# Attention with value sums over eight key tiles, a ring of three score banks and the projection among the maxima's banks

**Profile.** The page is one execution under the profiler, slowest core; times in us unless marked ns, Lnnn a source line. Parts: engine busy times, 40 slices in busy tenths (PEclk is TensorE's granted clock), DMA queues, the critical chain, the costliest instruction groups (busy, mean ns, idle before and its releaser), DMA issues. The chain is left out here.

```text
span 2879.4 us, 47965 instructions
## 1 busy us (share of the span) xinstructions
PE 2677.8 (93%) x12860; PEld 1499.6 (52%) x12860; DVE 1963.1 (68%) x2885; ACT 1902.2 (66%) x3324; POOL 472.4 (16%) x1164
## 2 busy tenths in 40 slices
PE   6999899998999988999889998899998999999978
PEld 3454465544655446554565545655455554565536
DVE  5786587855777467784767846787477884777725
ACT  3577656775567755777557775577755777557755
POOL 0122101321012310222102220023200223002220
PEclk8999999999999999999999999999999999999989
DMA  3000210012100121001210011100211002010001
GB/s 96 23 26 23 76 40 28 26 30 68 48 27 20 30 74 44 26 25 38 59 45 25 26 50 52 46 21 25 72 35 41 26 18 83 27 42 23 22 6 44
DMA packets 140936, 112.06 MB, mean 39 GB/s; under 512 B 9546, under 2 KB 135466, under 8 KB 140810
## 3 DMA queue, kind: packets, MB, share of 16 engines
q1 hardware_dynamic: 140810, 110.35, 13.3%
HBM read 51.60 MB, written 25.17 MB: 27 GB/s over the span
## 5 line engine op out<-in xcount | busy, mean ns | idle before, releaser
L551 DVE TENSOR_REDUCE MP<-PS 128x1 f32<-128x1024 f32 (+1 forms) x1024 | 1222.3, 1219 | 421.4 <-PE PS L833 419.0
L450 ACT ACTIVATE PE_<-PS 128x512 f32<-128x512 f32 x2048 | 1104.8, 594 | 409.2 <-PE PS L916 400.0
L916 PE MATMUL PS<-QA,KA 128*128 (+1 forms) x2048 | 732.4, 438 | 20.6 <-ACT PE_ L450 13.5
L833 PE MATMUL PS<-KA,QC 128*128 128x512 f32 (+1 forms) x2048 | 664.7, 431 | 19.0 <-issue 14.7
L916 PEld LDWEIGHTS PS<-QA,KA 128*128 128x128 f32 x2048 | 349.1, 190 | 553.1 <-ACT PE_ L450 464.1
L888 PE MATMUL PS<-PE_,V 128*32 128x512 f32 x4096 | 550.2, 609 | 0.1
L833 PEld LDWEIGHTS PS<-KA,QC 128*128 128x128 f32 x2048 | 378.2, 193 | 131.7 <-issue 45.3
L1014 PE MATMUL PS<-XNT,W 96*128 (+1 forms) x768 | 364.9, 628 | 19.9 <-issue 19.9
L325 POOL TENSOR_TENSOR TMP<-ST 128x4 f32<-128x4 f32 x192 | 35.9, 203 | 1922.4 <-DVE ST L582 1922.4
L1043 PE MATMUL PS<-W,T 128*128 128x192 f32 x1536 | 284.0, 339 | 39.3 <-DVE X L720 26.9
L1043 PEld LDWEIGHTS PS<-W,T 128*128 128x128 f32 x1536 | 265.4, 198 | 63.1 <-ACT T L487 56.1
(11 more groups left out here) (81 smaller groups left out, 1772.9 us busy)
## 6 DMA issues: line engine op xcount, KB each, us to landing
XL<-in_x SPq DMA_DIRECT2D x64, 384.0 KB, 3.7
XR<-in_x SPq DMA_DIRECT2D x64, 384.0 KB, 3.3
out_x<-X SPq DMA_DIRECT2D x64, 384.0 KB, 2.6
QC<-QA SPq DMA_DIRECT2D x208, 64.0 KB, 1.9
QA<-QA SPq DMA_DIRECT2D x64, 128.0 KB, 2.3
KA<-KA SPq DMA_DIRECT2D x64, 128.0 KB, 2.4
QC<-QA SPq DMA_DIRECT2D x8, 384.0 KB, 3.0
W<-in_fc SPq DMA_DIRECT2D x2, 288.0 KB
```

The source lines that it names most:

```text
L450: nc.scalar.activation(PE_[:, t % PS_SLOTS, :], PS[:, score_bank(j, t), :], ACT.Exp).then_inc(exp_done, 1)
L551: nc.vector.tensor_reduce(where, PS[:, bank:bank + 2, :], AX.XY, ALU.max).then_inc(max_done, 1)
L833: ins = nc.tensor.matmul(PS[:, bank + h, :], QC[:, slot * P:(slot + 1) * P], keys, start=True, stop=True)
L916: nc.tensor.matmul(PS[:, score_bank(j, t), :], KA[:, t * P:(t + 1) * P], QA[:, bass.ds(j * CH, CH)], start=True, stop=True).then_inc(s2_do ...
```

**Timings so far.**

- median of three runs: 2886.07 us
- lowest and highest run: 2877.88 and 2888.64 us
- span of the profiled execution: 2879.4 us
- TensorE busy: 2677.8 us, 93% of the span
- VectorE busy: 1963.1 us, 68%
- ScalarE busy: 1902.2 us, 66%
- GpSimd busy: 472.4 us, 16%
- queues of the data transfers: 13.5% of 16 engines' span

**Task.**

```python
def layer0(x):                       # per image, L = 4096 tokens
    q, k, v = x @ w_q, x @ w_k, x @ w_v          # 24 columns each
    attn = softmax(q @ k.T, axis=-1) @ v         # 4096 x 4096 scores, no scale
    return gamma * (attn @ w_o) + x
def layer1(x):
    xn = layernorm(x) * norm_w + norm_b
    # mean absolute gradients of xn's channel mean choose one of four scan directions
    # fc1 (192 -> 384), depthwise convolution of 3 along the scan, gelu, fc2 (384 -> 192)
    return x + block(scan(xn, direction))
```

**Change tried.** The value sums take eight key tiles at a time, in place of four, and the buffer of exponentials has sixteen places in place of eight. The score tiles go through banks 4, 5 and 7 in turn, in one order that also holds the maxima row and the two transposes. The output projection of a chunk is done in one piece into one of the two bank pairs of the units, and VectorE adds the residual to all four tiles at once. The products for the maxima read the queries from QA, without the copies in QC. The loop over the chunks is unrolled on all three engines.

```diff
+OCT = 8
+NO = NT // OCT
-PS_SLOTS = 8
+PS_SLOTS = 2 * OCT
+ROW_AFTER = 22
+NORM_AFTER = (20, 21, 22, 23)
+XN_AFTER = (27, 29)
+SUMS_AFTER = 2
+OUT_AFTER = 5
+RING = (4, 5, 7)
...
+def units_of(j):
+    return 4 * QT if j < NCH - 2 else 2 * QT if j == NCH - 2 else 0
+def ring_order():
+    order = []
+    for j in range(NCH):
+        for t in range(NT):
+            order.append(("score", j * NT + t))
+            if j < NCH - 1 and t == ROW_AFTER:
+                order.append(("row", j + 1))
+            if j >= 1 and t in XN_AFTER:
+                order.append(("xn", 2 * (j - 1) + XN_AFTER.index(t)))
+    return order
...
 # ScalarE
-            def attend(b, j, with_max, with_out):
+            def attend(b, j):
                 for t in range(NT):
-                    if t % WARM == 0:
-                        act.wait_ge(pv_done, b * (NCH * NQ) + j * NQ + (t // WARM + 1))
...
+                    n = j * NT + t
+                    if t % OCT == 0:
+                        act.wait_ge(pv_done, b * (NCH * NO) + (n // OCT + 1))
+                    act.wait_ge(s2_done, b * (NCH * NT) + (n + 1))
+                    nc.scalar.activation(PE_[:, t % PS_SLOTS, :], PS[:, ring_bank("score", n), :],
+                                         ACT.Exp).then_inc(exp_done, 1)
+                    if j < NCH - 1 and t == ROW_AFTER:
+                        maximum_row(b, j + 1, ring_bank("row", j + 1))
+                    if j >= 1:
+                        if t == SUMS_AFTER:
                             copy_sums(b, j - 1)
+                        if t in NORM_AFTER:
+                            normalise(b, j - 1, NORM_AFTER.index(t))
+                        if t in XN_AFTER:
+                            k = XN_AFTER.index(t)
+                            copy_xnt(b, j - 1, k, ring_bank("xn", 2 * (j - 1) + k))
...
 # VectorE
+            def add_layer0_pair(b, j):
...
+                dve.wait_ge(o_done, b * (2 * NCH) + j * 2 + 4)
+                bank = pair_bank("out", j)
+                ov = PS[:, bank:bank + 2, 0:2 * OW].rearrange("p h (t c) -> p h t c", c=OW)
+                nc.vector.reciprocal(RS[:, :, :], ov[:, :, :, C]).then_inc(rs_ready, 1)
...
+                for h in range(2):
+                    for t in range(2):
+                        ins = nc.vector.scalar_tensor_tensor(
+                            X1[:, j * TC + (2 * h + t), :], ov[:, h, t, 0:C], RS[:, h, t:t + 1], XR[:, 2 * h + t, :],
+                            ALU.mult, ALU.add)
+                    ins.then_inc(x1_ready, 1)
...
+            def attend(b, j):
+                def take(u):
+                    if u < units_of(j):
+                        unit = j * (4 * QT) + (AHEAD + u)
+                        take_max(b, unit, (u // QT + FIRST) % 4, u % QT, pair_bank("unit", unit))
+                for u in range(3):
+                    take(u)
+                if j >= 1:
+                    add_layer0_pair(b, j - 1)
+                take(3)
+                if j >= 1:
+                    token_statistics(b, j - 1, 0)
+                    token_statistics(b, j - 1, 1)
+                for u in range(4, 4 * QT):
+                    take(u)
...
 # TensorE
+            def sums_oct(b, j, o):
+                pe.wait_ge(exp_done, b * (NCH * NT) + (j * NT + OCT * (o + 1)))
...
+                for i in range(OCT):
+                    t, g = OCT * o + i, i % GROUPS
                     ins = nc.tensor.matmul(PS[g * G:(g + 1) * G, 6, :], V[:, t, :], PE_[:, t % PS_SLOTS, :],
-                                           start=(q == 0), stop=(q == NQ - 1))
+                                           start=(o == 0 and i < GROUPS), stop=(o == NO - 1 and i >= OCT - GROUPS))
                 ins.then_inc(pv_done, 1)
...
+            def ring_free(b, place):
...
+                kind, n = RING_ORDER[place - len(RING)]
+                if kind == "score":
+                    pe.wait_ge(exp_done, b * (NCH * NT) + (n + 1))
+                elif kind == "row":
+                    pe.wait_ge(qm_ready, b * NCH + (n + 1))
+                else:
+                    pe.wait_ge(xnt_a, b * (2 * NCH) + (n + 1))
...
+                for t in range(NT):
+                    n = j * NT + t
+                    ring_free(b, RING_PLACE["score", n])
+                    nc.tensor.matmul(PS[:, ring_bank("score", n), :], KA[:, t * P:(t + 1) * P], QA[:, j * CH:(j + 1) * CH],
+                                     start=True, stop=True).then_inc(s2_done, 1)
+                    u = t // 2
+                    if t % 2 == 1 and u < units_of(j):
+                        unit = j * (4 * QT) + (AHEAD + u)
+                        pair_free(b, PAIR_PLACE["unit", unit])
+                        scores_for_max(b, unit, j * TC + FIRST + u // QT, u % QT, pair_bank("unit", unit))
+                    if j < NCH - 1 and t == ROW_AFTER:
+                        ring_free(b, RING_PLACE["row", j + 1])
+                        maximum_row(b, j + 1, ring_bank("row", j + 1))
+                    if j >= 1:
+                        if t == OUT_AFTER:
+                            output_projection_pair(b, j - 1)
+                        if t in XN_AFTER:
+                            transpose_xn_ring(b, j - 1, XN_AFTER.index(t))
+                    if t % OCT == SUMS_AFTER:
+                        if t >= OCT:
+                            sums_oct(b, j, t // OCT - 1)
+                        elif j >= 1:
+                            sums_oct(b, j - 1, NO - 1)
```

More of the change, by code:

```diff
@@ L23 @@
 G = 32
-WARM = 4
+GROUPS = 4
 RW = CH // WW
-NQ = NT // WARM
-PS_SLOTS = 8
+OCT = 8
+NO = NT // OCT
+PS_SLOTS = 2 * OCT
 LN_EPS = 1e-5
@@ L36, with pair_order, ring_bank, pair_bank @@
 N_DIR = 17
+RECIPROCALS = NCH + 1
+ROW_AFTER = 22
[16 more added lines that the diff above has]
+    return order
+def pair_order():
+    order, unit = [], AHEAD
+    for j in range(NCH):
+        for t in range(1, NT, 2):
+            if t // 2 < units_of(j):
+                order.append(("unit", unit))
+                unit += 1
+            if j >= 1 and t == OUT_AFTER:
+                order.append(("out", j - 1))
+    assert unit == PAIRS, unit
+    return order
+RING_ORDER = ring_order()
+PAIR_ORDER = pair_order()
+RING_PLACE = {what: place for place, what in enumerate(RING_ORDER)}
+PAIR_PLACE = {what: place for place, what in enumerate(PAIR_ORDER)}
+def ring_bank(kind, n):
+    return RING[RING_PLACE[kind, n] % len(RING)]
+def pair_bank(kind, n):
+    return 2 * (PAIR_PLACE[kind, n] % 2)
 def conv_seq_two_layers(nc, x, wqkv, wo, gamma, nwb, nwc, nbc, nb0, sw1, sb1, sw2, sb2,
@@ L85, in conv_seq_two_layers @@
         XR = sb("XR", [P, TC, C])
-        RS = sb("RS", [P, 2])
+        RS = sb("RS", [P, 2, 2])
         X1 = sb("X1", [P, NT, C])
@@ L130, in conv_seq_two_layers @@
         parts_copied = [sem(f"parts_copied{i}") for i in range(NCH // 2)]
-        first_loaded = sem("first_loaded")
-        qt_loaded = [sem(f"qt_loaded{k}") for k in range(4)]
         s1_done = sem("s1_done")
@@ L188, in conv_seq_two_layers @@
         NW = len(loads)
[L190 to L196, removed]
         def hidden_bank(m):
@@ L246, in prepare @@
                         copy_parts(n, 0)
-                    if c == 6:
-                        first_tiles(n)
                 for i in range(1, NCH // 2):
                     copy_parts(n, i)
[L252 to L260, removed]
             def residual(b, j):
@@ L265, in residual, with attention @@
                 sp.dma_start(XR[:, :, :], chunk_of(x_t, b, j)).then_inc(xr_loaded, 16)
[L267 to L274, removed]
-                    residual(b, j)
[L277 to L282, removed]
+            def attention(b):
+                with sp.Fori(0, NCH) as j:
+                    residual(b, j)
             def store(b, c):
@@ L294, in _ @@
                 prepare(b + 1)
-                with sp.Fori(0, NCH - 2) as c:
+                with sp.Fori(0, NCH) as c:
                     store(b, c)
-                first_window(b + 1)
-                store(b, NCH - 2)
-                store(b, NCH - 1)
             attention(B - 1)
@@ L392, in copy_sums, with copy_xnt @@
             def copy_sums(b, j):
-                act.wait_ge(pv_done, b * (NCH * NQ) + j * NQ + (NQ + 2))
+                act.wait_ge(pv_done, b * (NCH * NO) + j * NO + (NO + 2))
                 act.wait_ge(o_done, b * (2 * NCH) + j * 2 + 2)
                 nc.scalar.activation(PVS[:, :], PS[:, 6, :], ACT.Copy).then_inc(pvs_ready, 1)
-            def copy_xnt(b, c, k):
+            def copy_xnt(b, c, k, bank):
                 act.wait_ge(xnt_done, b * (2 * NCH) + c * 2 + (k + 3))
                 nc.scalar.activation(XNT[:, k, :].rearrange("p (w h) -> p w h", h=HH)[:, :, bass.ds(c * RW, RW)],
-                                     PS[0:HC, 7, :].rearrange("p (h w) -> p w h", w=WW), ACT.Copy).then_inc(xnt_a, 1)
```

(159 more changed lines are left out.)

12 lines of the change are left out of this document (1 added, 11 removed).

**Forecast.** TensorE was taken to bound the attention stage. Per chunk, gains of 1.4 and 0.3 us less a 0.6 charge gave 1.1, for seven chunks 7.7 us per image, 62 us for eight images: 2824 us, range 2770 to 2875.

**Effect.** The edit cost 2.6% of the run time.

The changed kernel takes 2963.14 us (median of four runs, 2957.02 to 2969.55) against 2887.36 us for the kernel before beside it: ratio 1.0265, 95% interval 1.0241 to 1.0289. It is slower by 76 us, where 62 us faster had been forecast. The profiled execution took 2957.02 us, its span is 2955.2 us.

The account below looks back on a forecast made before the run.

Parts of the forecast that it names:

- What bounds the stage: Attention stage: TensorE, busy for all of 27.62 us per chunk, bounds it; only shortening its own chain counts.
- Four passages saved at 0.35 us, 1.4 per chunk: TensorE between scores and value sums: summing over eight tiles halves the passages, four fewer per chunk, gaining 1.4 us.
- The charge of 0.15 us per eight tiles, 0.6 per chunk, for scores that come in a clump: VectorE's units: sums hold back scores nearly 2 us, then four units need 4.9 us, offered within 3.7; loss 0.6 per chunk.
- The third bank and the joined projection, 0.3 us of gain per chunk: Score ring and output projection: the bank removes short waits for ScalarE, the joining a passage; perhaps 0.3 us together.
- The last chunk, no gain expected: Eighth chunk of an image: without maxima, ScalarE's 594 ns per tile paces it, so no gain.
- The strongest way to the other side: VectorE's joined additions and ScalarE's work in the score ring hold TensorE: 0.5 us lost per chunk, 2918 us; slower 0.10.

**Why the prediction was wrong.**

**What bounds the stage: right before the change, not after it.** The prediction held that only TensorE's own chain counts, as VectorE and ScalarE had 22.46 and 20.62 us of work in a chunk of 27.62. Those 5 to 7 us of slack are an average. The two engines read what TensorE writes, and can use their slack only if scores are waiting while TensorE sums. In a group of eight key tiles with no work for another chunk in it (a plain group) ScalarE works for 4.47 us and then waits for 1.69, which makes the 6.16 of the group; TensorE, freed of a passage between scores and sums, waits for its readers instead: its weight loads waited 0.6 us for VectorE's maxima there, and 1.3 us for ScalarE's exponentials in the next group, which has the maxima row and four normalisations.

**Four passages saved at 0.35 us, 1.4 per chunk: right in size for a plain group, and not realised.** With VectorE's reductions and ScalarE's exponentials cut to half their columns, a plain group of eight took 5.70 us and two groups of four 6.08: 0.38 saved. With full readers it took 6.15 against 6.22 in the kernel before. Over a whole chunk even the lighter readers left only 0.44 us (26.77 against 27.21), where passages, third bank and joined projection together had been put at 1.7: the groups with row, transposes and projection gave back 1.08 of four times 0.38.

**The charge of 0.15 us per eight tiles, 0.6 per chunk, for scores that come in a clump: the step that failed.** It counted buffers (four units of work, two of room) and took the rest as overlap. Measured, the full readers cost a chunk 2.10 us with the change (28.87 against 26.77 with the lighter ones) and 0.44 before it (27.65 against 27.21): 1.66 more, where 0.6 had been charged. In a plain group it is 0.45 (6.15 against 5.70) after 0.14 (6.22 against 6.08), 0.31 more and twice the charge. And the charge was the same for every group, and laid on VectorE alone. Where ScalarE also has the maxima row and four normalisations, the group takes 7.39 us with sums of eight, ScalarE idle for 1.00 of them, and 6.52 with sums of four, idle for 0.15. The two terms make up the outcome: 0.44 gained and 1.66 lost are the 1.22 us by which a chunk grew.

**The main cause is the sums of eight themselves.** With the sums put back to four key tiles and everything else as changed the kernel took 2900.8 us, 0.6% above the kernel before, against 2963.1: 62 of the 76 us. In the kernel before, with its two score banks, sums of eight alone cost 162 us (3045.7 us against 2883.6 beside it).

**The third bank and the joined projection, 0.3 us of gain per chunk: half right.** The third bank matters with sums of eight: with the projection back in bank 7 and only two banks for scores, row and transposes, a plain group took 6.69 us in place of 6.15, and the kernel 3141 us. But little is queued when a sum begins: in the changed kernel's trace the sum that started at 149.76 us found ScalarE with one tile left, done 0.71 us later, and so did the next. For two tiles and a unit TensorE needs 0.92 us (two steps of 0.46) and VectorE 1.16, so in eight tiles it gains a lead of four times 0.24, about 1 us, which doesn't cover a sum of 1.85. The joined projection is a loss. The group with it takes 8.31 us, 2.16 more than a plain one, where its halves cost two groups of four 1.4 (3.92 + 3.70 us, less 6.22). TensorE's timeline of the changed kernel around it:

```profile
144.57 0.61 PE L860 MATMUL PS<-KA,QA 128*128 128x512 f32 x2
145.59 1.57 PE L922 MATMUL PS<-WO,PVS 128*128 128x193 f32 x8 [0.40 <-DVE MP L563]
...
148.87 0.73 PE L860 MATMUL PS<-KA,QA 128*128 128x512 f32 x2 [0.29 <-DVE X L599]
```

It waits 0.40 us until VectorE has emptied a pair of banks, and the next unit 0.29 until the additions have emptied the projection's. In the kernel before, with the additions in halves and a bank for the projection, TensorE has no such wait there. With the projection back in bank 7 that group fell by 0.37 us, although the scores then had only two banks.

**The last chunk, no gain expected: it lost 2.6 us on average.** It has no maxima, and the score tiles had four banks there and now have three; TensorE's weight loads waited 10.0 us for ScalarE's exponentials in it, 5.5 before (first image). In images where the granted clock stayed at 1.00 it took 21.2 us in the kernel before, 23.0 with the sums of four put back, and 24.2 as changed: 1.2 us go with the sums of eight, 1.8 with something else in the change. No run sets the banks apart.

**The strongest way to the other side** was put as VectorE's additions in one piece and ScalarE's extra work in the score ring. Its place in the trace was right (the groups with row and projection are the long ones, 7.39 and 8.31 us against a plain 6.15, and the plain one did not grow), its main cause was not: moving two normalisations into the next group gained nothing (2968.2 us), and with sums of four the same work cost a group 6.52 us in place of 7.39.

What stays open is the last 0.6%: the changed kernel with sums of four is 17 us above the kernel before beside it. Its chunks are 0.28 us longer. By the starts of the sums the group with the projection takes 8.05 us there, with a wait of 0.39 for VectorE, against 7.62 (3.92 + 3.70) in the kernel before, and the other three groups together 19.90 against 20.06. That points to the joined projection, but no run has put it, or the unrolled loops, back on their own with sums of four.

**What to carry to other kernels.**

Joining two pauses of a pipeline into one saved its passage here only where the engines behind it had half their work (5.70 us against 6.08). Those engines need enough work in the queue for the longer pause. Count what is in the queue when the pause begins, not how many buffers there are: a producer whose work takes a fifth less time than its readers' (0.92 us against 1.16 here) gains one tile in five. And read slack by stretch: an engine that is idle for a quarter of a chunk can still hold up the others in each group of it, since its work and its wait then add up to the period.

**What the runs showed of the hardware that was not expected.**

A sum of eight lasted nearly twice as long where TensorE's granted clock fell. In chunk 6 of the first image the sums from 278.01 to 281.44 took 3.43 us in place of 1.85, with a granted clock of 0.53 in the stretch, near the lower level of 1.2 GHz; in the 5.3 us ahead of it, at full clock, TensorE had been busy for 3.92 with waits of 0.22 to 0.42 us for ScalarE. Waits like these do not settle it: ahead of the sum at 304.32, in chunk 7, TensorE had been busy for 4.12 of 5.60 us, with waits of 0.22 to 0.43, and that sum took 1.85 us at full clock (busy time by stretch, changed kernel; the last line is ahead of the sum at 304.32):

```profile
272.60:277.90 5.30, 3.92 (x16) 1.67 (x12) 0.00 (x0) 4.66 (x11) 0.00 (x0) 1.00 0.01 2
278.00:281.40 3.40, 3.40 (x17) 0.59 (x16) 0.95 (x1) 1.40 (x3) 3.22 (x2) 0.53 0.02 5
298.60:304.20 5.60, 4.12 (x20) 1.43 (x11) 0.00 (x0) 4.21 (x10) 0.00 (x0) 1.00 0.00 0
```

The Trainium skill, "TensorE: Matmul & The Clock Gate", Part 1, has two states of the clock, half and full rate, by how busy the array has been; the trace agrees with the two levels (3.43 us against 1.85, not quite twice as long). That chunk took 29.13 us against 27.48 in the images where the clock stayed up. The clock fell in one of the last two chunks in five of the eight images of the changed kernel and in six of the kernel before, so these falls are no part of the 76 us.
